# A chain of two transformer layers on eight cores: the zeros of the dummy products set first, eight of them in the setup instead of six, and two instead of one in each place of the weights' folding

## The chip, the cores and the metric

The kernel runs on the 8 cores of one Trainium2 chip. Each pair of cores works on one of the four batches, and both cores of a pair compute the same. The metric is the device time in microseconds (us) of the slowest core, from one launch to its end. Engines of a core are named as in the profile: PE is TensorE, DVE VectorE, ACT ScalarE, POOL GpSimd, SP SyncE.

## What is computed

A tensor x of 4 x 512 x 128 runs through six steps. The change stands in the first of them, the attention part of the first feed-forward block:

```python
def _rmsnorm(x, g):
    return x * jax.lax.rsqrt(jnp.mean(x * x, axis=-1, keepdims=True) + EPS) * g

def _mla(h, Wq, Wdkv, Wuk, Wuv, Wo):
    q = (h @ Wq).reshape(B, S, HEADS, hd)
    c = h @ Wdkv
    k = (c @ Wuk).reshape(B, S, HEADS, hd)
    v = (c @ Wuv).reshape(B, S, HEADS, hd)
    scores = jnp.einsum('bqhd,bkhd->bhqk', q, k) / jnp.sqrt(jnp.asarray(hd, h.dtype))
    scores = jnp.where(causal, scores, jnp.asarray(-1000000000.0, h.dtype))
    a = jax.nn.softmax(scores, axis=-1)
    ...
    return out @ Wo

x = x + 0.5 * _L0_ffn_ref(_layernorm(x, axis=-1), ...)
x = x + _L0_attn_ref(_layernorm(x, axis=-1), ...)
x = x + 0.5 * _L0_ffn_ref(_layernorm(x, axis=-1), ...)
x = x + 0.5 * _L1_ffn_ref(_layernorm(x, axis=-1), ...)
x = x + _L1_attn_ref(_layernorm(x, axis=-1), ...)
x = x + 0.5 * _L1_ffn_ref(_layernorm(x, axis=-1), ...)
```

The first line of these is the block with `_mla` (causal attention with 16 heads of 8 columns) and the experts behind it. D is 128, and Wdkv is 128 x 64.

## The kernel before

A core holds its batch of 512 tokens as four tiles of 128 x 128 (`k.x`) and keeps everything between the steps on chip. The program is a row of parts: `setup`, then an attention, the experts, and so on (`whole`). Every part has a block of code for each of the five engines. Within a part engines wait for each other by semaphores. Between two parts there is a meeting of all five: `leave` lets an engine drain and count itself out (L116), and `enter` makes it wait until all five have left the part before. So nothing of a part starts on any engine before the last engine has left the one ahead of it. Instructions of an engine run in the order in which they are written.

The work around the change, in order of the program:

- `setup`: SyncE and ScalarE request x and the raw weights of the first attention (L230 to L239). GpSimd sets `ident` to zero (L246) and then `blank` (L247), a tile of zeros of 128 x 512 in bf16, makes `ident` the identity (L249), and sets `v_ones`. VectorE sets `kT` and makes `centre`, the identity less 1/D. TensorE waits for `blank` alone and then multiplies zeros by zeros into a bank that nobody reads, six times (L267). Such a product is called a dummy here; it computes nothing and keeps TensorE at work.
- Behind the meeting, in the first attention: SyncE requests the rest of the weights, twelve loads (`MlaFold.load`). GpSimd sets `half2` (L579). VectorE takes the statistics of x (`variances`). TensorE turns the four tiles of x (L819).
- The folding of the weights (`MlaFold`), between the turns and the first products with x: VectorE multiplies g1 into `wdkv` (L313) and `wq` (L314) once the raw weights have landed. TensorE multiplies `wdkv` with `centre` (L331) and `centre` with `wq` (L333). VectorE copies the first result to `wdkvT` (L317), TensorE multiplies it with Wuk and Wuv (L336), and VectorE copies both results to `w_mla` (L322, L324).
- TensorE then multiplies x with `w_mla`, for queries and keys (L829: four products of 128 x 256 in fp32, eight records in the profile) and for values (L832), and turns the parts of the queries and keys (L839). The scores begin behind that.

Dummies outside the setup come from a helper whose only line is L133, so all of them have that line in the profile:

```python
def keep_clock(pe, k, bank, n):
    for _ in range(n):
        pe.matmul(bank[:, :], k.blank[:, 0:P], k.blank[:, :], start=True, stop=True)
```

Three calls of it stand in `MlaFold.pe`, each with n = 1: behind the turns of x and before L331, behind L333 and before L336, behind L336 and before L829. They write bank 5, which nobody reads until the products of L829 are done. Later calls, with n from 1 to 13, stand in every part; the change doesn't touch them.

Of the kernel before, what the change touches and what calls it, by code (L numbers as in the profile page):

```python
# [114 lines left out]
def leave(eng, k):  # L115
    eng.drain().then_inc(k.left, 1)  # L116
# [13 lines left out]
# [6 lines that stand above are left out]
def load_table(act, k, function):  # L136

    act.activation(k.unread[:, :], k.ident[:, 0:1], function)
# [82 lines left out]
def setup(nc, k, a):  # L221

    w = k.raw
    with ExitStack() as ctx:
        take = Semaphores(nc, ctx, k)
        consts = take("consts_made")
        with Part(k) as block:
            @block.sync
            def _(sp):
                sp.dma_start(w.g1[:, :], a["L0_ffn_g1"].rearrange("(p o) -> p o", o=1)).then_inc(k.mla_in, 16)  # L230
                sp.dma_start(w.wdkv[:, :], a["L0_ffn_Wdkv"]).then_inc(k.mla_in, 16)
                sp.dma_start(w.wq[:, :], a["L0_ffn_Wq"]).then_inc(k.mla_in, 16)
                leave(sp, k)

            @block.scalar
            def _(act):
                act.dma_start(k.x[:, :, :], a["L0_attn_x"].rearrange("b (t p) d -> p (b t) d", p=P)).then_inc(k.x_in, 16)
                act.dma_start(w.wukv[:, 0:D], a["L0_ffn_Wuk"]).then_inc(k.mla_in, 16)
                act.dma_start(w.wukv[:, D:2 * D], a["L0_ffn_Wuv"]).then_inc(k.mla_in, 16)  # L239
                act.wait_ge(k.ident_ok, 1)  # L240
                load_table(act, k, ACT.Exp)
                leave(act, k)

            @block.gpsimd
            def _(pool):
                pool.memset(k.ident[:, :], 0.0).then_inc(consts, 1)  # L246
                pool.memset(k.blank[:, :], 0.0).then_inc(k.blank_ok, 1)  # L247
                pool.wait_ge(consts, 1)
                pool.affine_select(out=k.ident[:, :], in_=k.ident[:, :], compare_op=ALU.not_equal, fill=1.0,  # L249
                                   base=0, pattern=[[-1, P]], channel_multiplier=1).then_inc(k.ident_ok, 1)  # L250
                pool.memset(k.v_ones[:, :, :, :], 0.0).then_inc(k.ones_made, 1)
                pool.wait_ge(k.ones_made, 1)
                pool.memset(k.v_ones[:, :, :, HD:HD + 1], 1.0).then_inc(k.ones_made, 1)
                leave(pool, k)

            @block.vector
            def _(dve):
                dve.memset(k.kT[:, :, :, :], 0.0)
                dve.wait_ge(k.ident_ok, 1)
                dve.tensor_scalar(k.centre[:, :], k.ident[:, :], 1.0 / D, None, ALU.subtract)  # L260
                leave(dve, k)

            @block.tensor
            def _(pe):
                pe.wait_ge(k.blank_ok, 1)
                for _ in range(6):
                    pe.matmul(k.bank[7][:, :], k.blank[:, 0:P], k.blank[:, :], start=True, stop=True)  # L267
                leave(pe, k)

# [15 lines left out]
class MlaFold:  # L285
# [40 lines left out]
    def pe(self, pe):  # L326

        k, w = self.k, self.k.raw
        keep_clock(pe, k, k.bank[5], 1)
        pe.wait_ge(self.scaled, 1)  # L330
        pe.matmul(k.bank[6][0:64, 0:P], w.wdkv[:, :], k.centre[:, :], start=True, stop=True).then_inc(self.ps, 1)  # L331
        pe.wait_ge(self.scaled, 2)
        pe.matmul(k.bank[4][:, 0:D], k.centre[:, :], w.wq[:, :], start=True, stop=True).then_inc(self.ps, 1)  # L333
        keep_clock(pe, k, k.bank[5], 1)
        pe.wait_ge(self.evac, 1)
        pe.matmul(k.bank[3][:, 0:2 * D], w.wdkvT[:, :], w.wukv[:, :], start=True, stop=True).then_inc(self.ps, 1)  # L336
        keep_clock(pe, k, k.bank[5], 1)
        pe.wait_ge(self.done, 2)


# [2274 lines left out]
```

## Time and profile before

| what | us |
|---|---|
| median of 3 runs | 436.24 |
| lowest and highest of them | 435.81, 471.16 |
| the profiled execution, its own time | 436.29 |
| its span, on the slowest core (core 3) | 434.5 |
| shortest span of a core in it | 430.7 |
| busy in the span: PE, DVE, ACT, POOL | 404.1, 286.9, 225.4, 167.9 |

A span runs from a core's first instruction to its last. The time of an execution is longer than the span of its slowest core by what lies around it. A row of a timeline has the start, the duration, the engine (PE the products, PEld the weight loads), the line, the operation, the output and inputs, and the number of instructions merged into it; in brackets the idle time before it and what ended that. The duration of one product contains the time that it takes to come out of the array, so products in a row are closer together than one of them lasts.

### The profile page before, as it was taken

How to read it: one execution, taken by the hardware profiler on the slowest of the kernel's cores; microseconds unless marked ns; L12 is line 12 of the kernel's file. 1: busy time of each engine (PE TensorE's matmuls, PEld its weight loads, DVE VectorE, ACT ScalarE, POOL GpSimd, SP SyncE). 2: the span in 40 equal slices, each digit the busy share in tenths (PEclk: the TensorE clock that was granted, in tenths of full speed). 3: DMA queues.
4: the chain of work that ended last, by engine and by line, in shares of the span. 5: the costliest groups of instructions: out<-in, count | busy, mean ns of one | idle time of the engine just before them, and what ended most of it. 6: DMA issues, size and time to landing. Idle time of an engine off the chain costs nothing.

```text
span 434.5 us, 8846 instructions; the slowest of 8 cores (430.7 to 434.5 us)
## 1 busy us (share of the span) xinstructions
PE 404.1 (93%) x2978; PEld 249.7 (57%) x2978; DVE 286.9 (66%) x1085; ACT 225.4 (52%) x498; POOL 167.9 (39%) x428
## 2 busy tenths in 40 slices
PE   8889989999899999889999999998999999998897
PEld 3545445776333324444456777676787878673265
DVE  5698715348988844898533368874848484838973
ACT  2499765234698884598845233333363636251121
POOL 5285581803431121485670005301725353537100
PEclk9999999999999999999999999999999999999999
DMA  4760000000000000000004660000000000000000
GB/s 103 192 194 2 2 0 2 0 2 1 2 1 2 0 2 0 2 2 2 2 2 116 187 177 10 2 2 2 1 2 0 2 1 2 2 1 0 2 2 26
DMA packets 13948, 11.38 MB, mean 26 GB/s; under 512 B 1288, under 2 KB 12880, under 8 KB 13904
## 3 DMA queue, kind: packets, MB, share of 16 engines
q1 hardware_dynamic: 13216, 10.50, 9.0%
q8 instruction: 24, 0.39, 0.4%
q10 hardware_dynamic: 688, 0.33, 0.3%
q14 instruction: 20, 0.16, 0.1%
HBM read 10.56 MB, written 0.26 MB: 25 GB/s over the span
## 4 chain that ended last, share of the span: by engine, by line
PE 66%; DVE 15%; ACT 9%; POOL 5%; issue 3%; DMA 1%; DVEq 0%; ACTq 0%; POOLq 0%
PE bank L903 8%; PE bank L133 7%; PE bank L1257 6%; PE bank L1242 5%; PE bank L890 4%; PE bank L868 4%; PE bank L2514 3%; PE bank L2550 3%; DVE att_rowmax L775 3%; ACT mla_probs L695 2%; PE bank L839 2%; PE bank L2474 2%; PE bank L829 2%; PE bank L1733 2%; DVE masked L772 2%
## 5 line engine op out<-in xcount | busy, mean ns | idle before, releaser
L133 PE MATMUL bank<-blank 128*128 128x512 bf16 x248 | 66.5, 383 | 4.1 <-DVE mosa_work L1515 3.3
L772 DVE CUSTOM_DVE_ANT_0 masked<-bank,mask_wide 128x512 bf16<-128x512 f32 (+3 forms) x128 | 57.0, 487 | 7.3 <-PE bank L868 6.0
L695 ACT ACTIVATE mla_probs<-bank 128x512 f32<-128x512 f32 (+1 forms) x96 | 46.8, 536 | 7.6 <-PE bank L890 7.1
L775 DVE TENSOR_REDUCE att_rowmax<-bank 128x1 f32<-128x512 f32 x64 | 40.2, 683 | 5.2 <-PE bank L868 5.0
L695 ACT ACTIVATE att_probs<-bank 128x512 f32<-128x512 f32 x64 | 34.4, 604 | 8.9 <-PE bank L890 8.5
L133 PEld LDWEIGHTS bank<-blank 128*128 128x128 bf16 x248 | 22.7, 101 | 25.8 <-DVE mosa_work L1515 7.3
L868 PE MATMUL bank<-attn_kT,mla_qT_max 128*128 128x512 bf16 (+3 forms) x128 | 33.5, 302 | 3.3 <-DVE mla_rowmax L772 1.7
L1257 PEld LDWEIGHTS bank<-expert_w,moe_hidden 128*128 128x128 f32 x256 | 30.6, 192 | 7.8 <-issue 5.7
L616 POOL TENSOR_SCALAR_AFFINE_SELECT mla_probs<-mla_probs 128x128 f32<-128x128 f32 (+1 forms) x96 | 29.7, 331 | 11.8 <-ACT mla_probs L695 11.0
L890 PE MATMUL bank<-mla_qT,attn_kT 128*128 128x512 bf16 (+3 forms) x128 | 31.4, 301 | 1.8 <-ACT mla_probs L695 1.6
L1132 ACT ACTIVATE moe_hidden<-bank 128x512 f32<-128x512 f32 x32 | 17.2, 596 | 30.0 <-PE bank L1242 29.9
L1189 DVE SCALAR_TENSOR_TENSOR y<-bank,moe_gates,y 128x128 f32<-128x128 f32 x48 | 13.5, 344 | 28.9 <-PE bank L1257 28.9
L1257 PE MATMUL bank<-expert_w,moe_hidden 128*128 128x128 f32 x256 | 31.0, 276 | 0.4 <-ACT moe_hidden L1132 0.4
L1242 PE MATMUL bank<-moe_hT,expert_w 128*128 128x512 f32 x64 | 29.9, 595 | 0.0
L868 PE MATMUL bank<-attn_kT,att_qT_max 128*128 128x512 bf16 x64 | 23.7, 380 | 1.9 <-DVE att_rowmax L775 1.3
L684 ACT COPY attn_kT<-bank 64x512 bf16<-64x512 bf16 x42 | 24.4, 581 | 0.3
L890 PE MATMUL bank<-att_qT,attn_kT 128*128 128x512 bf16 x64 | 23.7, 382 | 0.4 <-ACT att_probs L695 0.2
L868 PEld LDWEIGHTS bank<-attn_kT,mla_qT_max 128*128 128x128 bf16 x128 | 11.8, 97 | 20.8 <-DVE mla_rowmax L772 13.5
L903 PE MATMUL bank<-mla_probs,attn_v_ones 128*32 128x512 f32 (+3 forms) x256 | 23.1, 444 | 0.6 <-DVE mla_o L790 0.5
L839 PE MATMUL bank<-identb,attn_q_parts 128*128 128x128 bf16 x192 | 18.6, 219 | 1.3 <-POOL attn_q_parts L605 0.9
L839 PEld LDWEIGHTS bank<-identb,attn_q_parts 128*128 128x128 bf16 x192 | 13.0, 97 | 11.4 <-POOL attn_q_parts L605 3.7
L890 PEld LDWEIGHTS bank<-mla_qT,attn_kT 128*128 128x128 bf16 x128 | 11.7, 97 | 13.1 <-ACT mla_probs L695 9.7
(419 smaller groups left out, 859.3 us busy)
## 6 DMA issues: line engine op xcount, KB each, us to landing
mosa_w_qkv<-in_L_ffn_Wqkv SPq DMA_DIRECT2D x1, 1536.0 KB
expert_w<-in_L_ffn_w SPq DMA_DIRECT2D x1, 1024.0 KB, 9.3
add_wp<-in_L_attn_Wp SPq DMA_DIRECT2D x4, 256.0 KB, 7.2
add_w<-in_L_attn_W SPq DMA_DIRECT2D x4, 256.0 KB, 7.7
add_w<-in_L_attn_W SPq DMA_DIRECT2D x1, 1024.0 KB, 10.1
mosa_w_out<-in_L_ffn_Wo SPq DMA_DIRECT2D x1, 512.0 KB
add_wqk<-in_L_attn_Wq SPq DMA_DIRECT2D x1, 512.0 KB, 5.7
add_wqk<-in_L_attn_Wk SPq DMA_DIRECT2D x1, 512.0 KB, 7.1
```

Of the source, the lines that this page charges most:

```text
L133: pe.matmul(bank[:, :], k.blank[:, 0:P], k.blank[:, :], start=True, stop=True)
L616: pool.affine_select(out=own, in_=own, compare_op=ALU.is_ge, fill=0.0, base=0, pattern=[[0, len(kts)], [1, P]], channel_multiplier=-1).the ...
L684: ins = act.copy(kT[own, p % KEY_BUFS, i - 1, :], TK[own, :])
L695: act.activation(probs[:, g % 2, 2 * (p % 2) + j, at[kt]:at[kt] + w], s2_bank("score", p, r)[:, 0:w], ACT.Exp).then_inc(probs_sb.sem, 1)
L772: dve.tensor_tensor_reduce(k.masked[:, n % 4, 0:keys(t)], S1[n % 3][:, 0:keys(t)], k.mask_wide[:, N - keys(t):N], 1.0, NEG, ALU.add, ALU.m ...
L775: dve.tensor_reduce(row, S1[n % 3][:, 0:keys(t)], AX.X, ALU.max).then_inc(max_read.sem, 1)
L839: ins = pe.transpose(dst[:, P * t:P * t + P], parts[:, t, 2 * p:2 * p + 2, :].rearrange("p h s -> p (h s)"), k.identb[:, :])
L868: ins = pe.matmul(S1[n % 3][:, 0:keys(t)], qT_max[:, p % QUERY_BUFS, P * t:P * t + P], kT[:, p % KEY_BUFS, j, 0:keys(t)], start=True, stop ...
L890: ins = pe.matmul(out[:, col:col + w], kT[:, p % KEY_BUFS, j, P * kt:P * kt + P], qT[:, buf, p % 2, q_from(kt):N], start=True, stop=True)
L903: ins = pe.matmul(AV[32 * j:32 * j + 32, q_from(kt):N], v_ones[:, kt, 4 * g + j, :], probs[:, g % 2, j, at[kt]:at[kt] + w], start=kt == ke ...
L1242: ins = pe.matmul(hid_bank(e, c)[:, :], w1[:, e, P * c:P * c + P], hT[:, :], start=True, stop=True)
L1257: ins = pe.matmul(dst, hidden[:, e % 2, c, P * t:P * t + P], w2[:, e, c, :], start=c == 0, stop=c == CH - 1)
```

## The change

On GpSimd `blank` is set before `ident`. TensorE makes eight dummies in the setup instead of six, and two instead of one in each of the three places of `MlaFold.pe`. Nothing else of the program changes.

```diff
--- before.py
+++ after.py
@@ -243,8 +243,8 @@
 
             @block.gpsimd
             def _(pool):
+                pool.memset(k.blank[:, :], 0.0).then_inc(k.blank_ok, 1)
                 pool.memset(k.ident[:, :], 0.0).then_inc(consts, 1)
-                pool.memset(k.blank[:, :], 0.0).then_inc(k.blank_ok, 1)
                 pool.wait_ge(consts, 1)
                 pool.affine_select(out=k.ident[:, :], in_=k.ident[:, :], compare_op=ALU.not_equal, fill=1.0,
                                    base=0, pattern=[[-1, P]], channel_multiplier=1).then_inc(k.ident_ok, 1)
@@ -263,7 +263,7 @@
             @block.tensor
             def _(pe):
                 pe.wait_ge(k.blank_ok, 1)
-                for _ in range(6):
+                for _ in range(8):
                     pe.matmul(k.bank[7][:, :], k.blank[:, 0:P], k.blank[:, :], start=True, stop=True)
                 leave(pe, k)
 
@@ -326,15 +326,15 @@
     def pe(self, pe):
 
         k, w = self.k, self.k.raw
-        keep_clock(pe, k, k.bank[5], 1)
+        keep_clock(pe, k, k.bank[5], 2)
         pe.wait_ge(self.scaled, 1)
         pe.matmul(k.bank[6][0:64, 0:P], w.wdkv[:, :], k.centre[:, :], start=True, stop=True).then_inc(self.ps, 1)
         pe.wait_ge(self.scaled, 2)
         pe.matmul(k.bank[4][:, 0:D], k.centre[:, :], w.wq[:, :], start=True, stop=True).then_inc(self.ps, 1)
-        keep_clock(pe, k, k.bank[5], 1)
+        keep_clock(pe, k, k.bank[5], 2)
         pe.wait_ge(self.evac, 1)
         pe.matmul(k.bank[3][:, 0:2 * D], w.wdkvT[:, :], w.wukv[:, :], start=True, stop=True).then_inc(self.ps, 1)
-        keep_clock(pe, k, k.bank[5], 1)
+        keep_clock(pe, k, k.bank[5], 2)
         pe.wait_ge(self.done, 2)
```

TensorE at the head of the program, from the setup (L267) to the turns of x (L819):

```order
 L263 UNCONDITIONAL_BRANCH
-L267 MATMUL bank<-blank 128x512 x6
+L267 MATMUL bank<-blank 128x512 x8
 L812 UNCONDITIONAL_BRANCH
 L819 MATMUL bank<-ident,x 128x128 x4
```

The branch between them is the border of the two parts. Two dummies come in ahead of it, and with them ahead of TensorE's `leave`.

TensorE in the folding, from the turns of x (L819) to the products of x with the folded weights (L829, here 4 instructions):

```order
 L819 MATMUL bank<-ident,x 128x128 x4
-L133 MATMUL bank<-blank 128x512
+L133 MATMUL bank<-blank 128x512 x2
 L331 MATMUL bank<-centre,raw_wdkv 64x128
 L333 MATMUL bank<-raw_wq,centre 128x128
-L133 MATMUL bank<-blank 128x512
+L133 MATMUL bank<-blank 128x512 x2
 L336 MATMUL bank<-raw_wukv,raw_wdkvT 128x256
-L133 MATMUL bank<-blank 128x512
+L133 MATMUL bank<-blank 128x512 x2
 L829 MATMUL bank<-w_mla,mla_xT 128x256 x4
```

One dummy more stands ahead of L331, of L336 and of L829.

GpSimd in the setup, `ident` and `blank` as above:

```order
 L244 UNCONDITIONAL_BRANCH
-L246 MEMSET ident 128x128
-L247 MEMSET blank 128x512
+L246 MEMSET blank 128x512
+L247 MEMSET ident 128x128
 L249 ISA
 L249 AFFINE_SELECT ident<-ident 128x128
```

The two settings change places; what reads `ident` stays behind both.

## Rows read from the trace of the kernel before

**Rows 1.** Spans and granted clock of the cores.

```profile
core 0: 431.1 us, clock 1.000
core 1: 431.6 us, clock 1.000
...
core 3: 434.5 us, clock 1.000
core 4: 434.0 us, clock 0.999
...
core 7: 430.7 us, clock 1.000
```

**Rows 2.** The chain that ended last, core 3: start, duration, what.

```profile
9.26 0.54 PE bank L133
```

**Rows 3.** Timeline of core 3, 0 to 17 us: start, duration, engine, line, what.

```profile
0.81 0.20 POOL L246 MEMSET ident<- 128x128 f32 x1 [0.29 <-POOLq L2602]
...
0.95 0.53 POOL L247 MEMSET blank<- 128x512 bf16 x1
...
1.53 2.74 PE L267 MATMUL bank<-blank 128*128 128x512 bf16 x6 [1.53 <-POOL blank L247]
...
4.36 0.10 POOL L579 MEMSET mla_half<- 128x8 f32 x1 [0.53 <-PEq L116]
...
4.82 1.09 PE L819 MATMUL bank<-ident,x 128*128 128x128 f32 x4 [0.54 <-DMA x<-in_L_attn_x]
...
5.69 0.63 PE L133 MATMUL bank<-blank 128*128 128x512 bf16 x1
...
5.95 0.26 DVE L313 TENSOR_SCALAR raw_wdkv<-raw_wdkv,raw_g 128x64 f32<-128x64 f32 x1
...
6.27 0.69 PE L331 MATMUL bank<-centre,raw_wdkv 128*64 128x128 f32 x2
...
7.48 0.63 PE L133 MATMUL bank<-blank 128*128 128x512 bf16 x1
...
8.04 1.22 PE L336 MATMUL bank<-raw_wukv,raw_wdkvT 64*128 64x256 f32 x2
...
9.78 3.78 PE L829 MATMUL bank<-w_mla,mla_xT 128*128 128x256 f32 x8
...
16.65 0.39 PE L839 MATMUL bank<-identb,attn_q_parts 128*128 128x128 bf16 x4
```

**Rows 4.** Timeline of core 0, 4.8 to 17 us.

```profile
4.85 0.97 PE L819 MATMUL bank<-ident,x 128*128 128x128 f32 x4 [0.58 <-DMA x<-in_L_attn_x]
...
5.66 0.38 PE L133 MATMUL bank<-blank 128*128 128x512 bf16 x1
...
6.40 0.43 PE L331 MATMUL bank<-centre,raw_wdkv 128*64 128x128 f32 x2 [0.36 <-DVE raw_wdkv L313]
...
7.09 0.38 PE L133 MATMUL bank<-blank 128*128 128x512 bf16 x1
...
7.40 0.70 PE L336 MATMUL bank<-raw_wukv,raw_wdkvT 64*128 64x256 f32 x2
...
8.03 0.39 PE L133 MATMUL bank<-blank 128*128 128x512 bf16 x1
...
8.68 2.00 PE L829 MATMUL bank<-w_mla,mla_xT 128*128 128x256 f32 x8 [0.27 <-DVE w_mla L324]
...
13.35 0.39 PE L839 MATMUL bank<-identb,attn_q_parts 128*128 128x128 bf16 x4
```

**Rows 5.** Timelines of cores 1 (two rows), 4 and 5.

```profile
6.52 0.25 DVE L313 TENSOR_SCALAR raw_wdkv<-raw_wdkv,raw_g 128x64 f32<-128x64 f32 x1 [0.85 <-DMA raw_wukv<-in_L_ffn_Wuv]
...
9.11 1.99 PE L829 MATMUL bank<-w_mla,mla_xT 128*128 128x256 f32 x8 [0.27 <-DVE w_mla L324]
...
10.09 3.49 PE L829 MATMUL bank<-w_mla,mla_xT 128*128 128x256 f32 x8
...
4.51 0.63 PE L819 MATMUL bank<-ident,x 128*128 128x128 f32 x4 [0.24 <-DMA x<-in_L_attn_x]
```

## The prediction

> **What bounds the kernel now.** I read the spans of the cores first, then the chain of waits of the slowest core, then the timelines of the first 17 us of several cores, since the change touches nothing behind that. In the spans the reader is to see two groups: cores 0, 1, 5 and 7 end between 430.7 and 431.6 us, cores 2, 3, 4 and 6 between 434.0 and 434.5 us [rows 1]. All eight run one program, and the kernel's time is that of the slowest. So the question is where some 3 us come from on four cores. The clock column doesn't say it: it reads 1.000 or a hair less on all of them.
>
> The timelines do. Cores 3 and 0 are a fair pair: they start the turns of x at 4.82 and 4.85 us [rows 3, 4]. On core 3 the eight records of L829, the products of queries and keys, take 3.78 us, on core 0 2.00 us. A dummy of 128x512 takes 0.63 us on core 3 and 0.38 us on core 0. The six dummies of the setup take 2.74 us, so they are (2.74 - 0.63) / 5 = 0.42 us apart. 512 columns in 0.42 us is the level of 1.2 GHz; at 2.4 GHz it is half, 0.21 us. From these durations the clock rises
>
> - on core 5 before its turns of x, which take 0.63 us there and 1.09 us on core 3 [rows 3, 5];
> - on core 0 during the turns: 0.97 us, and the dummy behind them takes 0.38 us [rows 4];
> - on core 1 in time for L829, 1.99 us [rows 5];
> - on cores 4 and 3 only during or behind L829, 3.49 and 3.78 us [rows 3, 5]; cores 2 and 6 are like them, by their spans.
>
> TensorE's work before the turns is the same on cores 0 and 3 to 0.03 us, yet the one is fast from then on and the other 8 us later. So the moment at which a core's clock may rise isn't tied to the start of the program, and the work that stands ahead of it (six dummies, a hole until x has landed, the turns, one dummy, a hole until the weights are scaled) is enough for some moments and not for others.
>
> What a late rise costs stands in the same rows. From L829 to the first turn of L839 core 0 needs 13.35 - 8.68 = 4.67 us, core 3 16.65 - 9.78 = 6.87 us. From L839 to the end of the span it is 431.1 - 13.35 = 417.8 us and 434.5 - 16.65 = 417.9 us. Nothing behind the head takes the difference back: what L839 gains on the slowest core is gained at the end, until another core is the slowest. On core 3 the last dummy of the folding stands in the chain of waits itself, with 0.54 us [rows 2].
>
> **The change part by part.**
>
> The zeros. `blank` is set where `ident` was, at 0.81 instead of 0.95 us [rows 3], so the first dummy starts 0.14 us earlier, at 1.39 us. `ident` and all its readers in the setup come some 0.1 us later, but the next part waits for TensorE (GpSimd's first instruction there, L579, is released by TensorE's sequencer [rows 3]), so this costs nothing.
>
> Eight dummies. Two more at 0.42 us are 0.85; less the 0.14, the setup ends 0.71 us later. All five engines wait for each other there, so everything behind moves: L579 from 4.36 to 5.07 us, the turns of x from 4.51 at the earliest (core 5) to about 5.22, VectorE's statistics, and the twelve loads in SyncE's queue by 0.71 too. The loads belong to later stages; were they what those stages wait for, rival 3 holds. On core 3, where x lands for a start at 4.82, the turns lose 0.40 us and the hole before them shrinks from 0.54 to some 0.2. VectorE there loses the same, so L313 comes at 6.35 at the latest and L331 0.32 us behind (6.27 - 5.95), at 6.67. On core 1 L313 waits for the raw weights until 6.52 [rows 5], so its L331 stays at 6.52 + 0.32 = 6.84: there the move costs nothing.
>
> Before L331. At 2.4 GHz the turns and two dummies are over by 5.22 + 0.63 + 0.42 = 6.27 us, before VectorE allows L331: nothing. At 1.2 GHz core 3's row goes turns to dummy 0.87, dummy to L331 0.58 (4.82, 5.69, 6.27), so now 5.22 + 0.87 + 0.42 + 0.58 = 7.09: +0.82.
>
> Before L336. At 2.4 GHz one dummy starts 0.31 us before L336 (7.09 and 7.40 on core 0) while `wdkvT` is copied; two need 0.42 and a load of weights. Between 0 (all covered) and 0.21 (all on the path) I take 0.2, the nearer to a cover that is already full. At 1.2 GHz the whole 0.42.
>
> Before L829. At 2.4 GHz the dummy starts 0.65 us before L829 (8.03, 8.68) while `w_mla` is copied, and two need 0.42: nothing. At 1.2 GHz the one stands in the chain already, so 0.4.
>
> The sum. A core that rises early: the worst is core 1, L829 at 9.11 + 0.2 = 9.31, L839 4.67 later at 13.98, span + 417.9 = 431.9 us. A core that rises only during the dummies before L331: 7.09, then 8.68 - 6.40 = 2.28 to L829 as on core 0, + 0.2, and up to 0.3 of the 0.52 that slow L331 and L333 cost (7.48 - 6.27 = 1.21 on core 3, 7.09 - 6.40 = 0.69 on core 0): 9.57 to 9.87, span 432.1 to 432.4. With eight cores one of the second kind is likely, the extreme of it isn't; I take 432.0 us. The profiled execution has 436.29 - 434.5 = 1.8 us around its span: **433.8 us**, 2.5 us or 0.6% below its own time, which is 0.05 above the median of 436.24. A change of 2%, 8.7 us, is about what a measurement of this kernel can tell from none; this is well inside it.
>
> What isn't shown by the trace is that the clock rises by L331 on every core. Bounds: if each core were like core 0, L829 would stand at 8.68 + 0.2, the span be 431.4 and the time 433.1. If none gains, the first rival's 438.0. I stay near the first end: the four early cores had 2.5 us of dummies, a hole of 0.24 to 0.58 us, the turns and one dummy; now it is 3.4 us of dummies, a hole of 0.2, the turns and 0.85, on every core.
>
> A rule weighed. Core by core one execution shows four different times of the rise [rows 3 to 5]. The Trainium skill ("TensorE: Matmul & The Clock Gate", Part 1) says the same of runs: for one kernel 6, 11 or 14 slow products, by the phase at its start. The trace agrees across its cores. Going by that rule alone the head is drawn anew in each run, and the slowest of eight draws would decide after the change as before.
>
> **The rivals.**
>
> 1. The clock stays low on at least one core through L829, and every added dummy is paid in full. Core 3's path: L331 at 7.09; L336 at 7.09 + 1.77 + 0.42 = 9.28 (8.04 - 6.27 = 1.77); L829 at 9.28 + 1.74 + 0.4 = 11.4 (9.78 - 8.04 = 1.74); L839 6.87 later at 18.3; span 436.2, **438.0 us, slower than before**. One core in eight decides. For it: four of eight do so now, and L829 ran for 3 us on core 3 before it rose. Against: the denser start. Chance 0.08. A rule of the skill speaks for this rival: the same page, Part 4, says that the full clock doesn't engage for products in transpose mode; then the turns of x would be a hole of 0.9 us that the change leaves. The trace disagrees, as core 0 rises within its turns [rows 4].
>
> 2. It rises late, but by the added dummies before L829. Those are paid at 1.2 GHz and L829 is quick: 11.4 + 4.67 + 417.9 = 434.0, **435.8 us**. Chance 0.08.
>
> 3. The change doesn't give what it says: the head gains, but later stages wait for weights that are requested 0.71 us later, or the slow cores aren't slow from the head alone: **436.3 us**. Against it: 417.8 and 417.9 us behind L839 on a quick and a slow core. Chance 0.06.
>
> **How the numbers follow.** The forecast keeps 0.78, with its own range of 433.0 to 434.6. The range for 8 in 10 goes from 432.9, every core early, to 436.2: it takes in rival 2 and leaves out rival 1 and the most of rival 3. No case comes near 2% on either side; 0.02 each stands for what I haven't seen, 0.96 for within 2%.
>
> **What would show it right or wrong.** Right: first dummy at 1.39 us, L579 at 5.07; L829 in about 2.0 us on all eight cores; L331 between 6.4 and 7.1; all spans in 431.2 to 432.4 instead of two groups. The mechanism wrong: one core with L829 at 3.5 us. A term wrong: L336 over 1.3 us behind L331 on a quick core (1.00 now, 1.2 expected). The rest wrong: L839 by 14.5 us on every core and yet a span over 433.

## The result and the profile after

| | before | changed |
|---|---|---|
| executions with a granted clock above 0.99 on every core, us | 435.81 to 436.89 | 433.66, 433.86, 434.00 |
| ratio, with its 95% interval | | 0.9945 [0.9931, 0.9958] |
| profiled execution: time, span of the slowest core | 436.29, 434.5 | 434.00, 432.2 |

The changed kernel takes 0.55% less, far within 2%, but clear of the noise. Times and counts of cores, here and below, leave out executions and cores with a mean granted clock of 0.97 or less, as some executions of either kernel have such cores and take 450 us or more: 4 of 7 with the change and 3 of 7 before (medians of all 7: 451.25 and 436.89 us), and in the first eight experiments 49 of 52 of the kernels tried and 12 of 18 of the kernel before, so it stays open whether the longer head makes them more frequent.

The spans of the changed kernel's cores, to be held against [rows 1]:

```profile
core 0: 432.2 us, clock 1.000
core 1: 431.8 us, clock 1.000
core 2: 431.1 us, clock 1.000
core 3: 431.4 us, clock 1.000
core 4: 432.0 us, clock 1.000
core 5: 431.9 us, clock 1.000
core 6: 431.6 us, clock 1.000
core 7: 431.2 us, clock 1.000
```

There are no two groups any more; the gap of 3 us is gone, and 1.1 us between the quickest and the slowest core are left.

The timeline of core 0, the slowest (start, duration, engine, line, what), against [rows 3]:

```profile
0.81 0.53 POOL L246 MEMSET blank<- 128x512 bf16 x1 [0.29 <-POOLq L2602]
...
1.39 3.59 PE L267 MATMUL bank<-blank 128*128 128x512 bf16 x8 [1.39 <-POOL blank L246]
...
5.07 0.11 POOL L579 MEMSET mla_half<- 128x8 f32 x1 [1.04 <-PEq L116]
...
5.21 1.09 PE L819 MATMUL bank<-ident,x 128*128 128x128 f32 x4 [0.23 <-PEq L116]
...
6.09 1.06 PE L133 MATMUL bank<-blank 128*128 128x512 bf16 x2
...
7.08 0.55 PE L331 MATMUL bank<-centre,raw_wdkv 128*64 128x128 f32 x2
...
8.41 0.70 PE L336 MATMUL bank<-raw_wukv,raw_wdkvT 64*128 64x256 f32 x2
...
9.04 0.60 PE L133 MATMUL bank<-blank 128*128 128x512 bf16 x2
...
9.62 1.99 PE L829 MATMUL bank<-w_mla,mla_xT 128*128 128x256 f32 x8
...
14.29 0.39 PE L839 MATMUL bank<-identb,attn_q_parts 128*128 128x128 bf16 x4
```

The first dummy is at 1.39 us, the setup ends 0.71 us later than before (L579 at 5.07, 4.36 before), the hole before the turns of x is 0.23 instead of 0.54 us, and L331 comes at 7.08. The clock rises only there: L331 takes 0.55 us, between 0.69 at the low and 0.43 at the high level, and everything behind it is quick. L829 takes 1.99 us; it took 3.78 on core 3 before. From L839 to the end of the span it is 432.2 - 14.29 = 417.9 us, as it was.

Core 2, whose clock is up before its turns of x, the quickest of the eight:

```profile
5.19 0.63 PE L819 MATMUL bank<-ident,x 128*128 128x128 f32 x4 [0.23 <-PEq L116]
...
6.27 0.43 PE L331 MATMUL bank<-centre,raw_wdkv 128*64 128x128 f32 x2
...
7.49 0.70 PE L336 MATMUL bank<-raw_wukv,raw_wdkvT 64*128 64x256 f32 x2
...
8.70 1.99 PE L829 MATMUL bank<-w_mla,mla_xT 128*128 128x256 f32 x8
...
13.36 0.39 PE L839 MATMUL bank<-identb,attn_q_parts 128*128 128x128 bf16 x4
```

Its turns take 0.63 us, and L331 waits for VectorE's L313, which starts at 5.97 us. L829 starts 0.92 us before that of core 0, and its span is 1.1 us shorter.

The chain of waits of core 0 (start, duration, what) still holds the dummies, in all three places of the folding:

```profile
6.30 0.85 PE bank L133 x2
...
8.04 0.43 PE bank L133 x2
...
9.10 0.54 PE bank L133 x2
```

That a dummy stands in the chain is no price by itself: the experiments below price the last 0.54 us at nothing.

### The profile page after: what moved, and what is told of

It reads as the page before. It is cut to its first block, busy times and chain, and to the rows that moved or that the text cites. A ratio compares the mean times of both kernels' runs of the same rounds, so it can differ in the third digit from the quotient of the medians.

```text
span 432.2 us, 8856 instructions; the slowest of 8 cores (431.1 to 432.2 us)
## 1 busy us (share of the span) xinstructions
PE 402.2 (93%) x2983; PEld 248.1 (57%) x2983; DVE 286.7 (66%) x1085; ACT 225.2 (52%) x498; POOL 168.7 (39%) x428
## 4 chain that ended last, share of the span: by engine, by line
PE 66%; DVE 14%; ACT 10%; POOL 5%; issue 4%; PEldq 1%; DVEq 0%; ACTq 0%; PEld 0%; POOLq 0%
PE bank L903 8%; PE bank L133 7%; PE bank L1257 6%; PE bank L1242 5%; PE bank L890 4%; PE bank L868 4%; PE bank L2514 3%; PE bank L2550 3%; DVE att_rowmax L775 3%; ACT mla_probs L695 2%; PE bank L839 2%; PE bank L2474 2%; PE bank L1733 2%; DVE masked L772 2%; PE bank L1668 1%
## 5 line engine op out<-in xcount | busy, mean ns | idle before, releaser
L839 PE MATMUL bank<-identb,attn_q_parts 128*128 128x128 bf16 x192 | 18.6, 219 | 1.4 <-POOL attn_q_parts L605 1.0
L839 PEld LDWEIGHTS bank<-identb,attn_q_parts 128*128 128x128 bf16 x192 | 13.0, 97 | 11.4 <-POOL attn_q_parts L605 3.7
```

The lines of the kernel that those rows point to most:

```text
L839: ins = pe.transpose(dst[:, P * t:P * t + P], parts[:, t, 2 * p:2 * p + 2, :].rearrange("p h s -> p (h s)"), k.identb[:, :])
```

## The experiments

Theory S: the stretch of dummies in the setup, longer and with a shorter hole behind it, brings the clock up on the late cores, and the folding's dummies only cost. Theory F: the denser folding does it. Theory D: the two groups of before were a draw, and any head draws alike. Below, a late core is one whose span is over 432.7 us; of the kernel before, no span in the runs beside the experiments lies between 432.1 and 433.3 us. (`twelve`, whose whole head is later, is not counted so.) The first four experiments ran on one chip, the next four on a second, the last four on a third. The kernel before ran beside each group, with 24 of 40, 46 of 70 and 38 of 116 cores late, 108 of 226 in all.

Diffs are against the changed kernel unless something else is said.

### The setup alone

```diff
-        keep_clock(pe, k, k.bank[5], 2)
+        keep_clock(pe, k, k.bank[5], 1)
...
```

(in all three places of `MlaFold.pe`)

> The zeros first and eight dummies in the setup, one dummy in each place of the folding as before. Theory S (the longer stretch of dummies in the setup, with the shorter hole behind it, is what brings the clock up on the four late cores): L829 takes about 2.0 us on all eight cores; without the extra folding dummies a late core has L331 at about 6.7 instead of 7.1 and a quick one L336 1.0 us behind L331 instead of 1.2, so spans of 430.9 to 431.9 and 433.3 to 433.7 us. Theory F (the denser folding is what brings it): some cores still have L829 at 3.5 us or more, moved by 0.4 to 0.7 us, spans up to 434.9, time 436.3 to 436.7. Theory D (before was a draw, any head gives the same mix): 435.8 to 436.3.

This run gives no time of the kernel; of 16 cores none is late, and they end between 430.6 and 431.6 us. L829 takes 1.99 us on all eight cores of the profile. L331 to L336 is 1.00 us on quick cores, and the latest L331 stands at 6.65. Theory S holds as far as 16 cores show, and F isn't needed.

### The folding alone

```diff
-                for _ in range(8):
+                for _ in range(6):
```

(and `ident` set to zero before `blank`, as before the change)

> Two dummies in each place of the folding, the setup as before (six dummies, ident set first). Theory F: the clock is up by L829 on all cores, 433.2 to 433.8 us. Theory S: at least one core stays at the low level into the folding or through it; those pay 0.4 to 0.8 us before L331, 0.42 before L336 and up to 0.4 before L829, so 435.3 us (rise before L829) to 437.7 us (rise behind it), and the slowest core starts L829 at 11 us or later. Theory D: 435.8 to 436.8.

Of 38 cores 8 are late (three at 432.8 and 432.9, five from 434.5 to 435.0 us), against 24 of 40 of the kernel before on the same chip; a whole execution took 436.82 us. So the folding's dummies seem to bring the clock up on more cores too, which I had not given them, but not on all, and the slowest of eight counts. Core 3 of the profile is a late one:

```profile
4.99 1.09 PE L819 MATMUL bank<-ident,x 128*128 128x128 f32 x4 [0.72 <-DMA x<-in_L_attn_x]
...
6.86 0.69 PE L331 MATMUL bank<-centre,raw_wdkv 128*64 128x128 f32 x2
...
9.06 1.22 PE L336 MATMUL bank<-raw_wukv,raw_wdkvT 64*128 64x256 f32 x2
...
11.04 3.08 PE L829 MATMUL bank<-w_mla,mla_xT 128*128 128x256 f32 x8
...
16.79 0.39 PE L839 MATMUL bank<-identb,attn_q_parts 128*128 128x128 bf16 x4
```

Here is the first rival's path: L336 comes 2.20 us behind L331 (1.77 + 0.43), L829 at 11.04 us and slow with 3.08 us. From L336 to L829 it is 1.98 us, 1.74 before: the dummy before L829 costs 0.24 at the low level, where I had 0.4. Of the theories none is right alone: S is right on which part makes the time, F on the direction of the other part.

### The zeros alone

```diff
-                for _ in range(8):
+                for _ in range(6):
...
-        keep_clock(pe, k, k.bank[5], 2)
+        keep_clock(pe, k, k.bank[5], 1)
```

(the last in all three places)

> The zeros first, nothing else: all dummies 0.14 us earlier. Theories S and F: the same two groups of cores as before, 435.6 to 436.3 us, since x still lands at 4.7 to 5.1 us and the hole before the turns grows by 0.14. Theory D: anything between 433.3 and 436.3, and in some executions no core is late.

436.33 us, and 18 of 28 cores late, against 24 of 40 before on the same chip. Dummies that start 0.14 us earlier change nothing that can be seen here. Theory D, which let any head draw anything, gets no support from this run, and none from the next ones.

### Turns in the place of the dummies

```diff
                 pe.wait_ge(k.blank_ok, 1)
-                for _ in range(8):
-                    pe.matmul(k.bank[7][:, :], k.blank[:, 0:P], k.blank[:, :], start=True, stop=True)
+                pe.wait_ge(k.ident_ok, 1)
+                for _ in range(16):
+                    pe.transpose(k.bank[7][:, 0:P], k.ident[:, :], k.ident[:, :])
```

(and `ident` set first)

> ident set first as before; in the setup TensorE waits for ident too and, in place of the eight dummies, turns ident sixteen times (fp32, 128x128, 0.21 us apart at the low level, as the turns of x are): from about 1.9 to 5.4 us. Folding with two dummies as in the changed kernel. If turns bring the clock up as dummies do: L829 in about 2.0 us on all cores, everything 0.5 us later than in the changed kernel, 434.0 to 434.6 us. If turns don't count (the rule of Part 4 on the clock gate): the clock is low at the turns of x on all cores and stays low on several through L829, so L829 of 3.5 us or more, spans over 436, 438 to 439 us.

Of 24 cores none is late; they end between 431.5 and 432.7 us. The lines of this kernel are one higher from here on (L268 the setup's turns, L820 those of x, L332 and L830 the products). Two of its cores, 4 and then 0:

```profile
1.96 3.65 PE L268 MATMUL bank<-ident 128*128 128x128 f32 x16 [1.96 <-POOL ident L249]
...
5.84 1.09 PE L820 MATMUL bank<-ident,x 128*128 128x128 f32 x4 [0.23 <-PEq L116]
...
6.72 1.03 PE L133 MATMUL bank<-blank 128*128 128x512 bf16 x2
...
7.68 0.43 PE L332 MATMUL bank<-centre,raw_wdkv 128*64 128x128 f32 x2
...
5.84 0.77 PE L820 MATMUL bank<-ident,x 128*128 128x128 f32 x4 [0.23 <-PEq L116]
...
9.39 1.99 PE L830 MATMUL bank<-w_mla,mla_xT 128*128 128x256 f32 x8
```

After sixteen turns and no dummy at all core 0's clock rises during its turns of x (0.77 us), core 4's before L332 (0.43 us), and L830 takes 1.99 us on all eight. On cores 2, 3, 6 and 7 the turns of x take 1.01, 0.82, 0.89 and 0.63 us, so five of eight clocks are up by the end of the turns of x; on cores 1, 4 and 5 (1.09 us) they rise behind them, where two dummies stand. The Trainium skill ("TensorE: Matmul & The Clock Gate", Part 4) says that the full clock doesn't engage for products in transpose mode. The measurement decides: on five cores the clock rose with nothing but fp32 turns ahead of it, and on the other three not later than before L332. With that the rule that spoke for the first rival is gone.

### The changed kernel once more

> The changed kernel once more, beside the variants. L829 about 2.0 us on all cores, spans of undisturbed cores between 431.0 and 432.3 us, 433.6 to 434.1 us. On a late core L331 at 7.0 to 7.1 and L336 1.2 us behind it.

433.68 us; 24 cores, none late, 431.0 to 432.0 us. With the 44 of the first executions, 68 cores without a late one.

### The last place alone

```diff
-        keep_clock(pe, k, k.bank[5], 2)
+        keep_clock(pe, k, k.bank[5], 1)
```

(in the places before L331 and before L336)

> Zeros first, eight in the setup, folding with 1, 1 and 2 dummies. Theory S (the setup alone brings the clock up, the folding's dummies only cost where they stand on the path): L829 in 2.0 us on all cores; before L331 a late core gains 0.42 us on the changed kernel (L331 at about 6.65), L336 1.00 us behind L331, and from L336 to L829 1.21 us as with two dummies (1.27 to 1.28 with one): spans 430.6 to 431.7, 433.2 to 433.6 us. Theory F: some cores late, 435.5 us or more.

18 cores, none late, 430.8 to 431.7 us: as in the setup alone. So one more dummy before L829 is free at the high level, as predicted. But L336 to L829 is 1.28 us (7.43 to 8.71 on core 0), not the 1.21 I expected from the changed kernel's rows: the 0.07 us isn't made in this place. That led to the run on the middle place.

### Seven in the setup

```diff
-                for _ in range(8):
+                for _ in range(7):
```

(and one dummy in each place of the folding)

> Zeros first, seven dummies in the setup, one in each place of the folding: the setup ends at about 4.64 instead of 5.06 us. If seven are enough for every core: L331 on a late core at about 6.3, spans 430.6 to 431.5 us, 433.0 to 433.4 us. If seven leave a stretch too thin for some cores: those have L829 of 3 us or more and spans of about 434.4, 436.1 us.

Of 16 cores 7 are late, up to 434.4 us. Against the setup alone only one dummy is gone; on this chip the two kernels with eight, the changed one and the last place alone, had none late of 42. Core 4 of the profile is late; core 5 has the same row of the turns at the same time and isn't:

```profile
1.39 3.17 PE L267 MATMUL bank<-blank 128*128 128x512 bf16 x7 [1.39 <-POOL blank L246]
...
4.78 1.09 PE L819 MATMUL bank<-ident,x 128*128 128x128 f32 x4 [0.23 <-PEq L116]
...
6.22 0.69 PE L331 MATMUL bank<-centre,raw_wdkv 128*64 128x128 f32 x2
...
9.73 3.78 PE L829 MATMUL bank<-w_mla,mla_xT 128*128 128x256 f32 x8
...
4.78 1.09 PE L819 MATMUL bank<-ident,x 128*128 128x128 f32 x4 [0.23 <-PEq L116]
...
6.23 0.52 PE L331 MATMUL bank<-centre,raw_wdkv 128*64 128x128 f32 x2
...
8.59 1.99 PE L829 MATMUL bank<-w_mla,mla_xT 128*128 128x256 f32 x8 [0.26 <-DVE w_mla L324]
```

Seven dummies are too few for some moments of the draw and eight were enough for all that were seen. The change stands close to an edge. The hole before the turns is 0.23 us on core 4 as in the changed kernel, so a short hole with seven dummies ahead of it isn't enough.

### Twelve in the setup

```diff
-                for _ in range(8):
+                for _ in range(12):
```

> Zeros first, twelve dummies in the setup, folding with two each: a price of a longer head with the clock certainly up. The four more take 0.22 to 0.42 us each, so the setup ends 0.9 to 1.7 us later (5.9 to 6.7 us) and L331 follows 1.3 us behind it or at 7.3 to 7.9 us. If a delay of the head reaches the end one to one: span = L839 + 417.9 us on every core, 432.0 to 433.0 us, 433.8 to 434.6 us. If something behind the head takes it back (rival 3's kind), the spans stay at 431.0 to 432.2 us.

22 cores end between 431.6 and 433.0 us, 432.4 in the mean, against 431.5 for the changed kernel on the same chip. Core 4 of the profile has the longest setup of the eight:

```profile
1.39 4.99 PE L267 MATMUL bank<-blank 128*128 128x512 bf16 x12 [1.39 <-POOL blank L246]
...
6.46 0.10 POOL L579 MEMSET mla_half<- 128x8 f32 x1 [2.43 <-PEq L116]
...
10.11 2.00 PE L829 MATMUL bank<-w_mla,mla_xT 128*128 128x256 f32 x8
...
14.78 0.39 PE L839 MATMUL bank<-identb,attn_q_parts 128*128 128x128 bf16 x4
```

On the eight cores of the profile the setup ends between 5.53 and 6.46 us and L331 stands at 6.77 to 7.68, both partly earlier than expected, as the clock rises within the twelve. L829 of core 4 stands 0.5 us behind that of the changed kernel's latest core, and from L839 to the end it is 432.5 - 14.78 = 417.7 us: the delay of the head reaches the end. This settles the third rival from the other side: the loads of later stages, here requested 6.46 - 4.36 = 2.1 us later than before the change, keep nobody waiting. Four dummies more only cost: 0.9 us in the mean, some 0.22 us each.

### The setup alone, for a time of the kernel

> The zeros first, eight in the setup, one dummy in each place of the folding, again, for a time of the whole kernel: spans of undisturbed cores 430.6 to 431.7 us, 433.3 us, 0.4 to 0.6 below the changed kernel, if the folding's added dummies only cost. If they guard against a rare late core, some of some thirty cores has L829 over 3 us and a span of 434.

Six executions: 433.42 us (433.2 to 433.6), 0.9945 [0.993, 0.996] of the kernel before, whose times on this chip were 433.89 to 436.49. No late core among 48, 430.6 to 431.7 us. By the spans this is 0.5 us below the changed kernel (431.7 against 432.2 on the slowest core seen). The two ran on different chips, so by the times I can only say that it isn't slower.

One of 14 executions of the kernel before on this chip took 433.89 us, with no core over 432.1. So before was a draw in this sense: once in the 20 executions beside the experiments all eight cores came up early. The Trainium skill ("TensorE: Matmul & The Clock Gate", Part 1) has the point of warm-up vary between runs of one kernel; the trace and these executions agree. With the change the good draw was the only one seen.

### The first place alone

```diff
-        keep_clock(pe, k, k.bank[5], 2)
+        keep_clock(pe, k, k.bank[5], 1)
```

(in the places before L336 and before L829)

> Zeros first, eight in the setup, folding with 2, 1 and 1. The price of the dummy before L331 alone: none on a core whose clock is up before its turns (L331 at 6.0 to 6.6 as VectorE and the landing allow), 0.42 us on a core whose clock rises behind 7 us (L331 at 7.05 to 7.09 instead of 6.65). L331 to L829 2.28 us on a quick core.

433.61 us, 0.9948 [0.993, 0.9966]; 32 cores, none late, 430.6 to 431.9 us. Nothing on quick cores (L331 at 6.22 and 6.36 us on two of them, 1.00 to L336, 2.28 to L829); on core 2, the latest, L331 stands at 6.97 us with the clock already up, 0.32 us behind the latest one of the setup alone (6.65). No core of the profile rose behind 7 us, so the 0.42 us expected there wasn't met.

### The middle place alone

```diff
-        keep_clock(pe, k, k.bank[5], 2)
+        keep_clock(pe, k, k.bank[5], 1)
```

(in the places before L331 and before L829)

> Zeros first, eight in the setup, folding with 1, 2 and 1. The price of the dummy before L336 alone, on every core: L331 to L336 1.21 us instead of 1.00, L336 to L829 1.21 instead of 1.28 if VectorE's own work between the two copies is what kept the 1.28, so L331 to L829 2.43 instead of 2.28: +0.15. If the 1.21 comes from the third place instead: L336 to L829 stays 1.28, and the sum is +0.21.

433.77 us, 0.9953 [0.9933, 0.9974]; 32 cores, none late, 430.9 to 431.9 us. L331 to L336 is 1.21 us and L336 to L829 1.21 or 1.22, so 2.43 in all, 0.15 more than with one dummy. Core 0 of this run, and below it the same two copies of VectorE on core 0 of the kernel before:

```profile
6.30 0.43 PE L331 MATMUL bank<-centre,raw_wdkv 128*64 128x128 f32 x2
...
7.51 0.70 PE L336 MATMUL bank<-raw_wukv,raw_wdkvT 64*128 64x256 f32 x2
...
7.91 0.28 DVE L322 COPY w_mla<-bank 128x128 f32<-128x128 f32 x1
...
8.25 0.42 DVE L324 COPY w_mla<-bank 128x256 f32<-128x256 f32 x1
...
8.73 1.99 PE L829 MATMUL bank<-w_mla,mla_xT 128*128 128x256 f32 x8 [0.20 <-DVE w_mla L324]
```

```profile
8.01 0.28 DVE L322 COPY w_mla<-bank 128x128 f32<-128x128 f32 x1
...
8.21 0.42 DVE L324 COPY w_mla<-bank 128x256 f32<-128x256 f32 x1
```

Before, L324 follows VectorE's own L322 by 0.20 us, 0.11 us behind the end of L336 (7.40 + 0.70 [rows 4]): VectorE's queue was the last to be ready. Now L324 comes 0.34 us behind L322 and 0.04 us behind the end of L336 (7.51 + 0.70): it follows the product. So 0.21 us more on TensorE meet 0.06 us of slack, and 0.15 are paid.

### Eight, with the zeros last

```diff
-                pool.memset(k.blank[:, :], 0.0).then_inc(k.blank_ok, 1)
                 pool.memset(k.ident[:, :], 0.0).then_inc(consts, 1)
+                pool.memset(k.blank[:, :], 0.0).then_inc(k.blank_ok, 1)
```

(and one dummy in each place of the folding)

> Eight in the setup, one in each place of the folding, ident set first as before. First dummy at 1.53 us, the setup ends 0.14 us later than with the zeros first (GpSimd's first instruction at 5.20 instead of 5.06), L331 of a late core at about 6.8 instead of 6.65, spans of undisturbed cores 430.7 to 431.8 us. If the 0.14 us matter for the clock itself, some core is late: L829 over 3 us.

433.77 us, 0.9951 [0.9935, 0.9966]; 40 cores, none late, 430.8 to 431.9 us. The setup ends at 5.21 us, and the latest L331 is at 6.80, 0.15 behind that of the setup alone. So the swap is worth its 0.14 us on cores whose clock rises last, once eight dummies stand there. For whether a core is late it did nothing in these 40. But four cores of the profile stay low through L331 (0.68 and 0.69 us), and in the profiles of the kernels with eight dummies and the zeros first none did (0.67 us at most), so the swap may add a little reserve.

## Why the prediction came out as it did

- Two groups of cores by the clock, the slow one worth about 3 us: right; in the profiles of `fold_only`, `zeros_only` and `seven_one` every late core has L829 at 3.08 to 3.78 us, every other one at 1.99, and from L839 to the end it is 417.7 to 417.9 us on all of them.
- The setup 0.71 us longer, first dummy at 1.39, L579 at 5.07: right to 0.01 us on cores that stay low in it. On cores whose clock rises within the eight dummies it ends a little earlier (5.05 on core 2).
- A core that rises during the dummies before L331: 7.09 and 9.57 to 9.87 us predicted for L331 and L829; 7.08 and 9.62 measured on core 0, span 432.2 where 432.1 to 432.4 was said. It takes one such core for likely; in the profile five of eight (0, 1, 4, 5 and 6) rise behind the turns of x.
- A core that rises early: I had core 1's late landing in it, 9.31 us for L829. In the profiled execution no landing was late and quick cores start it at 8.70 and 8.75. The slowest core was one of the other kind, so this didn't show.
- The sum of 432.0 us for the slowest span and 433.8 us for the time: 432.2 us in the profile, 433.66 to 434.00 us.
- The lower bounds of its signs were set too high: L331 starts at 6.27 us on core 2 and 6.32 on core 7 (6.4 to 7.1 said), and one span is 431.1 us (431.2 to 432.4 said). Its own sum for a quick core, 6.27 us, would have given the first.
- Mis-sized term: the dummy before L336, 0.2 us taken, 0.15 measured. It is 0.21 less 0.06 that VectorE's queue had hidden. The dummy before L829 at the low level, 0.4 taken, measured 0.24 in a rival's path.
- The step that failed is an attribution, not a term. The prediction leant on one denser start made of both parts. With eight dummies in the setup, no core of 186 in the five kernels with fewer folding dummies was late (431.9 us at most), so there the folding's second dummies only cost. Nor did the shorter hole suffice with seven dummies ahead of it (0.23 us and a late core 4 in `seven_one`). That the folding alone lowers the share of late cores (8 of 38) was not foreseen either.
- Its reading of core 0's rise within the turns, as against the rule on products in transpose mode, was not conclusive: dummies stand ahead of those turns. The run with turns alone decides it.
- Rival 1 did not occur with the change, but does with either part of it weakened: `fold_only` 435.0 us, `seven_one` 434.4 us on the slowest core. Its place was right. Its price of 436.2 us was not reached: the profiled path, core 3 of `fold_only`, ends at 434.5 us, since it starts 0.23 us earlier, pays less before L829, and needs 16.79 - 11.04 = 5.75 us to L839 instead of 6.87, its clock rising earlier within L829.
- Rival 2 did not occur with the change: the longest of its 68 spans is 432.2 us, against 434.0.
- Rival 3 is excluded by the twelve dummies, and by the 417.7 to 417.9 us behind L839 on all eight cores of the changed kernel.

Open stays why the same rows at the same time lead to a quick core 5 and a late core 4 in `seven_one`. TensorE's products up to L331 start within 0.01 us of each other on the two.

## What to carry to other kernels

On a kernel timed by its slowest core, compare the cores before the engines: a gap between groups of cores that run one program is a term of its own. The granted clock's mean didn't show this one, the duration of one repeated product did. Warm-up work pays until the clock comes up in time on every core, here with the eighth product, and from then on each further product costs time at the head (some 0.22 us each from eight to twelve); price each place alone, since a product that stands in the chain may be free (before L829) and one that looks hidden may not be (before L336).

## What the runs showed of the hardware

- The clock's rise isn't tied to the program's start: with the same records to 0.03 us it came during the turns at about 5 us on one core and not before the end of L829 at 13.6 us on another [rows 3, 4].
- fp32 turns brought the clock up as bf16 dummies did: on five of eight cores it was up by the end of the turns of x, with no dummy ahead of them, and of 24 cores none was late.
- At the edge one product counts: with seven dummies 7 of 16 cores were late, with eight none of 186.
- The clock column read 1.000 over stretches in which 512 columns took 0.42 us, the 1.2 GHz level.
